# Reordering the start of the scan loop in a Mamba decoder layer: decays and scans before the second direction's logarithms

**Profile.** One profiled execution on the slowest core, in us unless ns is written; L12 is line 12 of the kernel. 1 busy time (PEld: TensorE's weight loads), 2 busy tenths in 40 slices (PEclk: granted clock), 3 DMA queues, 4 the chain that ended last, 5 costly groups with the idle time before them and its releaser, 6 DMA issues.

```text
span 380.2 us, 5350 instructions
## 1 busy us (share of the span) xinstructions
PE 298.9 (79%) x1677; PEld 182.9 (48%) x1677; DVE 288.6 (76%) x456; ACT 247.2 (65%) x448; POOL 197.4 (52%) x131
## 2 busy tenths in 40 slices
PE   4999704999999998999999999889999753089600
PEld 3444404566565644445455457535565542079600
DVE  2757798899999999999999994799788563102335
ACT  2469777899999998999999984757657510022100
POOL 7400644999999998888988850200000105400073
PEclk9999955999999999999999999999999885559955
DMA  6986030322321333322331000000000000210212
GB/s 160 317 244 221 10 108 1 102 96 81 113 100 66 113 110 110 111 85 86 109 111 55 2 1 2 1 0 2 2 2 0 3 0 28 66 32 17 53 42 69
DMA packets 16767, 26.90 MB, mean 71 GB/s; under 512 B 1964, under 2 KB 10308, under 8 KB 16740
## 3 DMA queue, kind: packets, MB, share of 16 engines
q1 hardware_dynamic: 16036, 25.46, 21.3%
q0 software_dynamic: 704, 1.10, 1.0%
HBM read 24.00 MB, written 2.56 MB: 70 GB/s over the span
## 4 chain that ended last, share of the span: by engine, by line
PE 36%; DVE 30%; issue 11%; POOL 10%; ACT 7%; DMA 4%; SPq 0%; POOLq 0%; DVEq 0%; ACTq 0%
DVE arena L1131 19%; PE bank L681 16%; POOL arena L442 6%; PE bank L1008 3%; DVE acc L1141 3%; PE bank L898 3%; PE bank L917 2%; PE bank L1016 2%; PE bank L817 2%; PE bank L741 2%; PE bank L719 2%; POOL arena L478 2%; ACT arena L649 2%; DMA cw<-in_L_attn_convb_w 1%; DMA arena<-dispatched_tokens 1%
## 5 line engine op out<-in xcount | busy, mean ns | idle before, releaser
L442 POOL TENSOR_TENSOR arena<-arena,k_maskT 128x1024 f32<-128x1024 f32 x64 | 150.9, 2382 | 43.0 <-DVE arena L1118 22.4
L1131 DVE TENSOR_TENSOR_SCAN arena<-bank,arena 128x512 f32<-128x512 f32 x128 | 146.0, 1199 | 0.9 <-ACT bank L574 0.9
L681 PE MATMUL bank<-ident,arena 128*128 128x128 f32 (+1 forms) x726 | 110.4, 289 | 43.0 <-DVE arena L1131 23.5
L681 PEld LDWEIGHTS bank<-ident,arena 128*128 128x128 f32 (+1 forms) x726 | 82.1, 145 | 111.3 <-DVE arena L1131 69.8
L574 ACT ACTIVATE bank<-delta,a_neg 128x508 f32<-128x508 f32 x128 | 88.4, 692 | 10.0 <-DVE arena L1131 6.3
L817 PE MATMUL bank<-conv_in_T,ident 128*128 128x512 f32 x192 | 93.7, 598 | 0.0
L585 ACT ACTIVATE conv_in_T<-bank,c_col 128x256 f32<-128x256 f32 x192 | 80.4, 473 | 11.3 <-PE bank L681 10.6
L454 POOL TENSOR_SCALAR rstd<-moments 128x4 f32<-128x4 f32 x6 | 1.4, 242 | 83.4 <-DVE moments L1179 83.3
L817 PEld LDWEIGHTS bank<-conv_in_T,ident 128*128 128x128 f32 x192 | 31.8, 192 | 15.8 <-issue 14.8
L486 ACT ACTIVATE arena<-bank 128x512 f32<-128x512 f32 (+2 forms) x26 | 12.1, 490 | 32.8 <-PE bank L681 27.4
L1038 DVE COPY arena<-bank 128x160 f32<-128x160 f32 (+2 forms) x20 | 8.1, 433 | 30.9 <-PE bank L1016 17.3
(11 more groups left out here) (155 smaller groups left out, 299.1 us busy)
## 6 DMA issues: line engine op xcount, KB each, us to landing
k_maskT<-b_rows SPq DMA_DIRECT2D x32, 512.0 KB, 3.7
w_sb<-in_L_ffn_w SPq DMA_DIRECT2D x1, 2048.0 KB, 10.6
dispatched_tokens<-zeros SPq DMA_DIRECT2D x1, 640.0 KB, 16.4
expert_outputs<-arena SPq DMA_DIRECT2D x4, 160.0 KB, 2.0
x_tok<-in_x SPq DMA_DIRECT2D x1, 512.0 KB, 3.8
ctx_tok<-in_ctx SPq DMA_DIRECT2D x1, 512.0 KB, 4.1
out<-arena SPq DMA_DIRECT2D x2, 256.0 KB, 2.3
arena<-dispatched_tokens SPq DMA_DIRECT2D x1, 384.0 KB, 3.6
```

Of the source, the lines that this page charges most:

```text
L442: gp.tensor_tensor(dBx[g % 2][h], du[:, dr, h, :], b_bc[:, g % RING, :], ALU.mult).then_inc(dBx_ok, 1)
L681: return pe.transpose(dst, src, ident[0:src.shape[0], 0:src.shape[0]])
L1131: ve.tensor_tensor_scan(o, a, v, 0.0, ALU.mult, ALU.add).then_inc(scanned, 1)
```

**Old kernel.**

- time, median of 3 (lowest to highest): 380.46 us (380.46 to 384.38)
- profiled execution: its time, its span: 382.21 us, 380.2 us
- busy: PE, VectorE (DVE), ScalarE (ACT), GpSimd (POOL): 298.9, 288.6, 247.2, 197.4 us
- 128 scans, L1131 on DVE, 1,199 ns each: 146.0 us
- scans run from: 58.2 to 227.8 us (start of the last)
- stretch 57 to 229 us (172.0 us): DVE busy, PE busy, granted clock: 169.38, 158.85 us, 0.97
- stretch 58.18 to 62.00 us: granted clock: 0.50

**Computes.**

```python
def _mamba_dir(xz, conv_w, conv_b, xproj_w, dtproj_w, dt_bias, A_log, Dp):
    d_inner = xz.shape[1] // 2
    x, z = (xz[:, :d_inner], xz[:, d_inner:])
    u = _causal_conv_silu(x, conv_w, conv_b)
    x_dbl = jnp.einsum('bdl,kd->bkl', u, xproj_w)
    delta = jnp.einsum('dr,brl->bdl', dtproj_w, x_dbl[:, :r])
    Bm = x_dbl[:, r:r + n]
    Cm = x_dbl[:, r + n:]
    delta = jax.nn.softplus(delta + dt_bias[None, :, None])
    A = -jnp.exp(A_log)
    dA = jnp.exp(jnp.einsum('bdl,dn->bdln', delta, A))
    dBx = jnp.einsum('bdl,bnl,bdl->bdln', delta, Bm, u)
    h = _ssm_scan(dA, dBx)            # h[l] = dA[l] * h[l-1] + dBx[l]
    y = jnp.einsum('bdln,bnl->bdl', h, Cm)
    y = y + Dp[None, :, None] * u
    return y * jax.nn.silu(z)
out_f = _mamba_dir(xz, ...)
out_b = _mamba_dir(xz[:, :, ::-1], ...)[:, :, ::-1]
```

**Patch.** It reorders instructions; the arithmetic stays. On ScalarE, the first three decays (k = 0, 1, 2) go between the exponentials and the logarithms of direction 1, the two second-half silus of direction 1 move behind the load of the silu table, and the copies of `qkv` and of both C tiles move to VectorE. On VectorE, `add_rest(1, 1)` moves behind the first three scans, and the clearing of the bank edges moves ahead of `add_rest(1, 0)`. On GpSimd, the products of step 1 wait until `add_rest(1, 0)` has read its inputs, those of step 2 until `add_rest(1, 1)` has. TensorE's `turn_c(0)` and `skip` move later, and the plan of banks follows.

```diff
-        plan += [("u1_0", 4), ("u1_1", 5), ("z00", 6), ("z01", 7), ("z10", 0), ("z11", 1), ("c0", 3)]
-        plan += [("x1_0", 5), ("x1_1", 6), ("skip", 4), ("d100", 5), ("d101", 6), ("d110", 7), ("d111", 2), ("c1", 0)]
+        plan += [("u1_0", 4), ("u1_1", 5), ("z00", 6), ("z01", 7), ("z10", 0), ("z11", 1)]
+        plan += [("x1_0", 2), ("x1_1", 3), ("c0", 0), ("d100", 5), ("d101", 6), ("d110", 7), ("d111", 4), ("c1", 1), ("skip", 3)]
...
                 gp.wait_ge(b_in[g % RING], 16 * (g // RING + 1))
+                if g in (1, 2):
+                    for th in range(2):
+                        wait_read(gp, f"d1{g - 1}{th}")
...
             for th in range(2):
                 copy_rows(0, th)
-            evacuate("qkv", qkvoT[:, :, :], lambda ap: tiles(ap, 4))
-            for th in range(2):
-                silu_second(1, th)
             sc.preload_act_table(ACT.Exp)
             for h in range(NH):
                 exp_abs(0, h)
             sc.preload_act_table(ACT.Ln)
             for h in range(NH):
                 log_one_plus(0, h)
             sc.preload_act_table(ACT.Silu)
             for th in range(2):
                 silu_first(1, th)
-            for h in range(NH):
-                for th in range(2):
-                    evacuate(f"z{h}{th}", szT[:, h, half(th)], func=ACT.Silu)
-            sc.preload_act_table(ACT.Exp)
-            copy_c(0)
-            for th in range(2):
-                copy_rows(1, th)
+                silu_second(1, th)
+            silu_z(0)
+            silu_z(1)
+            copy_rows(1, 0)
+            silu_z(2)
+            silu_z(3)
+            copy_rows(1, 1)
+            sc.preload_act_table(ACT.Exp)
             for h in range(NH):
                 exp_abs(1, h)
+            sc.wait_ge(a_ok, 1)
+            for k in range(DA_BANKS):
+                decay(k)
             sc.preload_act_table(ACT.Ln)
-            copy_c(1)
             for h in range(NH):
                 log_one_plus(1, h)
             sc.preload_act_table(ACT.Exp)
...
-            sc.wait_ge(a_ok, 1)
-            for k in range(2):
-                decay(k)
...
             for g in range(STEPS):
-                decay(4 * g + 2)
+                if g:
+                    decay(4 * g + 2)
...
-            turn_c(0)
             for th in range(2):
                 project_rows(1, th)
-            pe.wait_ge(diag_ok, 1)
-            dst = to_fill(pe, "skip")
-            skip(dst, 0, 0, True)
-            filled("skip", skip(dst, 0, 1, False))
+            turn_c(0)
             for th in range(2):
                 wait_read(pe, f"x1_{th}")
             for j in range(2 * NH):
                 project_delta(1, j)
             turn_c(1)
+            pe.wait_ge(diag_ok, 1)
+            dst = to_fill(pe, "skip")
+            skip(dst, 0, 0, True)
+            filled("skip", skip(dst, 0, 1, False))
...
+            evacuate("qkv", qkvoT[:, :, :], lambda ap: tiles(ap, 4))
             evacuate("woutT", woutT[:, :, :], lambda ap: tiles(ap[:, 0:NH * P], NH))
             for h in range(NH):
                 add_rest(0, h)
             for h in range(NH):
                 add_log(h)
                 weigh_u(h)
-            evacuate("skip", acc[:, :, :], lambda ap: tiles(ap, VB))
-            for h in range(NH):
-                add_rest(1, h)
+            for dr in range(2):
+                evacuate(f"c{dr}", c_col[:, dr, :, :], ...)
             for k in range(DA_BANKS):
                 wait_read(ve, held_at_scan[k])
                 clear_edge(k, 0)
+            add_rest(1, 0)
+            evacuate("skip", acc[:, :, :], lambda ap: tiles(ap, VB))
             for dr in range(2):
                 wait_read(ve, f"c{dr}")
             for g in range(STEPS):
                 for i in range(4):
+                    if g == 0 and i == 3:
+                        add_rest(1, 1)
                     if i == 3:
                         for b in range(VB):
                             sum_y(g, b)
```

More of the change, by code:

```diff
@@ L512, in copy_rows @@
                 was_read(f"x{dr}_{th}", last)
-            def copy_c(dr):
-                evacuate(f"c{dr}", c_col[:, dr, :, :], lambda ap: tiles(ap[:, 0:B * QUAD], B)[:, :, C0 - QUAD:C0 - QUAD + N])
             def exp_abs(dr, h):
@@ L527, in log_one_plus, with silu_z @@
                 sc.activation(delta[:, dr, h, :], e, ACT.Ln, bias=1.0).then_inc(log_ok, 1)
-            wait_read(sc, "xproj")
-            for th in range(2):
-                silu_first(0, th)
-                silu_second(0, th)
-            for th in range(2):
-                copy_rows(0, th)
-            evacuate("qkv", qkvoT[:, :, :], lambda ap: tiles(ap, 4))
-            for th in range(2):
-                silu_second(1, th)
-            sc.preload_act_table(ACT.Exp)
-            for h in range(NH):
-                exp_abs(0, h)
-            sc.preload_act_table(ACT.Ln)
-            for h in range(NH):
[L543 to L548, removed]
-                    evacuate(f"z{h}{th}", szT[:, h, half(th)], func=ACT.Silu)
-            sc.preload_act_table(ACT.Exp)
-            copy_c(0)
-            for th in range(2):
-                copy_rows(1, th)
-            for h in range(NH):
-                exp_abs(1, h)
-            sc.preload_act_table(ACT.Ln)
-            copy_c(1)
-            for h in range(NH):
-                log_one_plus(1, h)
-            sc.preload_act_table(ACT.Exp)
+            def silu_z(q):
+                h, th = q // 2, q % 2
+                evacuate(f"z{h}{th}", szT[:, h, half(th)], func=ACT.Silu)
             def decay(k):
@@ L576, in decay @@
                               ACT.Exp, scale=a_neg[:, dr, h, n:n + 1]).then_inc(dA_ok, 1)
+            wait_read(sc, "xproj")
+            for th in range(2):
+                silu_first(0, th)
+                silu_second(0, th)
+            for th in range(2):
+                copy_rows(0, th)
+            sc.preload_act_table(ACT.Exp)
+            for h in range(NH):
+                exp_abs(0, h)
+            sc.preload_act_table(ACT.Ln)
+            for h in range(NH):
+                log_one_plus(0, h)
+            sc.preload_act_table(ACT.Silu)
+            for th in range(2):
+                silu_first(1, th)
+                silu_second(1, th)
[5 more added lines that the diff above has]
+            copy_rows(1, 1)
+            sc.preload_act_table(ACT.Exp)
+            for h in range(NH):
+                exp_abs(1, h)
+            sc.wait_ge(a_ok, 1)
+            for k in range(DA_BANKS):
+                decay(k)
+            sc.preload_act_table(ACT.Ln)
+            for h in range(NH):
+                log_one_plus(1, h)
+            sc.preload_act_table(ACT.Exp)
             def weigh(g, b):
@@ L1149, in _ @@
                 weigh_u(h)
-            evacuate("skip", acc[:, :, :], lambda ap: tiles(ap, VB))
-            for h in range(NH):
-                add_rest(1, h)
+            for dr in range(2):
+                evacuate(f"c{dr}", c_col[:, dr, :, :], lambda ap: tiles(ap[:, 0:B * QUAD], B)[:, :, C0 - QUAD:C0 - QUAD + N])
             for k in range(DA_BANKS):
```

**Forecast.** Once the scans run, VectorE was taken to bound the kernel. The first scan 8.9 us earlier, less 3.7 us given back before the fourth, made a gain of 5.2 us: 375.2 us, range 373.0 to 377.8.

**Outcome.** Faster: a run takes 1.4% less time than it did.

| | before | after |
|---|---|---|
| time, median (lowest to highest), 8 runs each | 380.51 us (380.11 to 384.38) | 377.33 us (374.55 to 1016.54) |
| ratio after / before, 95% interval | | 0.9857 [0.9818, 0.9897] |
| profiled execution: its time, its span | 382.21 us, 380.2 us | 379.05 us, 377.3 us |
| busy: PE, DVE, ACT, POOL | 298.9, 288.6, 247.2, 197.4 us | 301.1, 287.2, 246.0, 196.9 us |
| first scan starts, last scan starts | 58.18, 227.84 us | 50.99, 224.64 us |

One execution of the changed kernel took 1,016.5 us; the ratio leaves it out, the median of 8 counts it. The medians lie 3.2 us apart; the means, without that execution, are 381.55 and 376.64 us, 4.9 apart.

The account below looks back on a forecast made before the run.

Parts of the forecast that it names:

- what moves the first scans moves the end: VectorE, once the scans run: busy nearly without a gap until the last scan; order as before from the fourth scan.
- Direction 1's exponentials start 2.2 us earlier: ScalarE, ahead of the scans: direction 1's exponentials start at about 43.2 us instead of 45.38.
- add_rest(1, 0) takes 3.3 us without the products beside it: VectorE's sum without GpSimd's products: 0.68 + 1.23 + 1.29 us and gaps, 3.3 us; its subtraction alone took 3.25 beside them.
- The first scan starts 8.9 us earlier: VectorE, after the sum and a skip copy of 0.7 us: first scan at about 49.3 us instead of 58.18.
- 3.7 us are given back between the third and the fourth scan: VectorE: add_rest(1, 1) now stands there, 3.3 us, plus about 0.4 us where GpSimd's held-back products of step 1 overlap it.
- The strongest way to a slower kernel: Products overlap all of add_rest(1, 1), some 3 us; TensorE's longer low clock, some 4; about 382 us; slower by over 1%: 0.04.

Follow-up runs that it names:

- a second series: The changed kernel run once more, unaltered, beside the kernel before: 373.98 us (4 runs) against 383.11 us (7 runs), ratio 0.9770.
- the four altered kernels: Changed kernel without holds, 383.37 us; with whole sums, 374.57 us; with whole sums and decays behind logarithms, 375.78 us; kernel before with one hold, 377.02 us.

**Why the prediction was right.**

The forecast was 375.2 us, a gain of 5.2 us or a ratio of 0.986. Measured were ratios of 0.9857 and, in a second series, 0.9770. The medians, 377.33 and 373.98 us, lie on either side of the forecast, 3.2 and 9.1 us below those of the kernel before. Set-up and the stages behind the scans, which the forecast took as fixed, move by several us from execution to execution, so that the total alone could not have told 5.2 us from 3 or 9, and its closeness is in part luck. The traces show the forecast gain itself: from a point of the set-up that the change does not touch, the second copy of direction 0's rows, to the start of the last scan, the distance fell from 203.0 and 203.1 to 198.0 and 197.6 us. Of this, 5.1 us were won by the fourth scan. From there to the last scan it takes 165.1 to 165.7 us in every profile, as the forecast had it: what moves the first scans moves the end.

**The main cause is that GpSimd's products no longer run beside VectorE's sums of direction 1.** In the kernel before, these products stretched the first two operations of add_rest(1, 0), the sum of direction 1's first half, by 3.1 us (1.77 and 3.25 us instead of 0.69 and 1.23), the largest term of the gain; 0.9 us of it is paid back, since a held product now meets add_rest(1, 1). The exponentials of direction 1 start 2.2 us earlier. The clearing of the bank edges and the first decay behind it, 1.0 us between the last sum and the first scan, are gone from there, and the skip copy, 0.6 us, has taken that place. Together these are 4.8 of the 5.1 us to the fourth scan; the rest lies in how neighbouring instructions overlap.

Two runs bear the main cause out. With one hold alone added to the kernel before, the distance to the last scan falls from 203.0 to 199.97 us and the time to 377.0 us. With only the two holds taken out of the changed kernel, the distance is 202.98 us, as in the kernel before, and the time is 383.4 us, beside 380.6 for the kernel before; without the holds products stretch both sums, one more than in the old order, and this eats up what the other moves earn. The mechanism shows in VectorE's subtraction of two operands in SBUF: 1.23 us alone, 3.25 us while GpSimd multiplies. It is not the DMA traffic: with GpSimd idle it took 1.23 us even while the DMA engines moved 280 GB/s. The scan, which reads one operand in PSUM, takes the same either way, 3.44 us for three with GpSimd idle and with GpSimd multiplying. The Trainium skill, page "SBUF — State Buffer", section "SBUF: two separate sides", says that a GpSimd operation that reads SBUF and a VectorE operation with two SBUF inputs (or in a 2-port mode) take one port pair in turn, each for a whole instruction. These traces agree: products of 2.35 us, and subtractions that grow by 2.0 us.

Point by point:

- *Direction 1's exponentials start 2.2 us earlier.* Right: 18.33 instead of 20.50 us behind the second copy of direction 0's rows, 2.17 us. Two silus and a copy left ScalarE's chain ahead of direction 0's exponentials, and the wait of 1.97 us for TensorE is gone, with the skip product that had stood ahead of direction 1's projections. No run moved the silus or the skip product alone, so how the 2.17 us divide is not shown. Putting these moves, with the earlier clearing of the bank edges, on top of the hold brought the fourth scan forward by another 2.3 us (from 34.75 to 32.42 us behind that copy of the rows); the time went from 377.0 to 375.8 us.
- *add_rest(1, 0) takes 3.3 us without the products beside it.* Right: 3.2 us, from 47.20 to 50.39.
- *The first scan starts 8.9 us earlier.* Right: 8.97 us.
- *3.7 us are given back between the third and the fourth scan.* Right: from the first to the fourth scan it takes 8.2 instead of 4.3 us, 3.9 more, and over the whole loop 3.5 to 4.0. The contention with the product of step 1 was put at 0.4 us and took 0.88 (1.57 instead of 0.69 us).
- *The strongest way to a slower kernel: late products over all of add_rest(1, 1), some 3 us, and TensorE's low clock for several steps longer, some 4 more.* Neither came. The hold on step 2 kept the products off its subtraction; without the holds such an overlap did show, 2.0 us on one operation. The granted clock stayed at 0.50, the lower level, until some 5.5 us behind the start of the fourth scan in both kernels (it rose between 67 and 68 us before, between 64 and 65 after), so the low stretch moved with the scans and grew no longer.

What the prediction did not draw out: the early decays and the split of the sums, which give the change its name, earn nothing taken together. In the changed kernel VectorE is busy for 11.86 of the 12.00 us from the first sum to the fourth scan, so an earlier first scan is paid for by the sum that now stands behind it. With the sums whole ahead of the first scan, the kernel reached its fourth scan 0.7 us earlier than the changed one, since no product then meets a sum, and took 374.6 us. With the three decays put back behind the logarithms as well, the fourth scan came 0.6 us later, since it is then the first decay that the first scan waits for, and the time was 375.8 us. Together the split (-0.7) and the early decays (+0.6) come to about -0.1 us. The forecast sum was right because it charged the moved sum in full.

**What to carry to other kernels.**

When two engines slow each other on SBUF, look for the one with slack. Here it was GpSimd, which in the kernel before idled 10.25 us ahead of its products of step 2: one wait on its queue made it idle 7.80 us earlier on and brought the scans forward by 3 us. Work that is moved ahead on the engine that bounds the stage only helps if it fills idle time there; follow the first instruction behind both the moved and the displaced work (here the fourth scan), not the first one moved. And compare traces from an event ahead of the change, for the spans carry differences from elsewhere.

**What the runs showed of the hardware.**

Two stretches that the change does not touch move the time by several us. Ahead of it, the same eight matmuls took 4.95 us in one execution and 3.62 in another; the longest single one took 1,057 ns where the median is 594, though the granted clock of both stretches is recorded as 1.00. Four earlier ones, from about 9 us on, took 1.90 us in four of the eight profiles and 3.62 in the first profiles of both kernels, also at a recorded 1.00. Why is open.

Behind the scans, one profile of the kernel before needed 152.4 us and the other 156.0, and the changed kernel without holds also 156.0. Windows at the end of attention in the two profiles of the kernel before, in this order (columns: window, its length, busy time and instructions of PE, PEld, DVE, ACT, POOL, then granted clock, DMA share, GB/s):

```profile
300.00:305.00 5.00, 4.14 (x34) 3.10 (x38) 0.45 (x3) 1.91 (x4) 0.00 (x0) 0.66 0.01 3
305.00:310.00 5.00, 3.13 (x35) 2.40 (x33) 2.90 (x12) 1.05 (x3) 0.00 (x0) 1.00 0.00 0
```

```profile
300.00:305.00 5.00, 4.53 (x42) 2.98 (x38) 0.84 (x3) 1.58 (x2) 0.00 (x0) 0.50 0.00 0
305.00:310.00 5.00, 3.20 (x13) 2.39 (x11) 2.42 (x10) 0.40 (x2) 0.00 (x0) 0.50 0.00 0
```

In the longer one TensorE stays at the lower of its two levels, 1.2 GHz, through both windows; in the shorter it is back at 2.4 GHz for the second. All eight profiles fall in line: from 76 to 78 us behind the start of the last scan the granted clock is 1.00 in the six that need 152.2 to 152.7 us behind it, and 0.50 in the two that need 156.0. The whole execution's mean clock goes with it: the 13 executions of the kernel before that ran beside the four altered kernels either show a clock of 0.902 or more and 379.5 to 380.6 us, or 0.894 or less and 383.5 to 384.6 us. What decides which of the two an execution takes is not settled here. The low mean was recorded far more often without a wait ahead of GpSimd's products of step 1 (20 of 32 executions) than with one (2 of 23), but no run tested why, and the time that comes of it was no part of the forecast.
